# Attention's batch loop written out: a decoder block on one Trainium2 core

**Trace summary.** One profiled execution on the slowest core, in us unless ns is written; L12 is line 12 of the kernel. 1 busy time (PEld: TensorE's weight loads), 2 busy tenths in 40 slices (PEclk: granted clock), 3 DMA queues, 4 the chain that ended last, 5 costly groups with the idle time before them and its releaser, 6 DMA issues. The chain is left out here.

```text
span 1117.1 us, 20227 instructions
## 1 busy us (share of the span) xinstructions
PE 1011.9 (91%) x7320; PEld 708.4 (63%) x7320; DVE 741.3 (66%) x1189; ACT 571.0 (51%) x864; POOL 191.0 (17%) x172
## 2 busy tenths in 40 slices
PE   3989898999698979799868999969999999999998
PEld 3544443444466656556447888758887887887887
DVE  4998998987788969879765888565225333533222
ACT  3857666666796757758435777342222222222221
POOL 2022131322213261322520111120000010000000
PEclk9989899899888969879788999989999999999999
DMA  8024343331725361623344333140002012000001
GB/s 310 18 80 158 134 160 113 113 140 72 246 81 183 130 223 42 223 89 121 135 155 168 123 126 121 48 161 1 12 26 76 1 38 75 1 1 29 9 1 38
DMA packets 53237, 111.12 MB, mean 99 GB/s; under 512 B 5096, under 2 KB 5152, under 8 KB 53152
## 3 DMA queue, kind: packets, MB, share of 16 engines
q1 hardware_dynamic: 50224, 101.47, 26.4%
q0 software_dynamic: 2560, 8.39, 2.2%
q10 hardware_dynamic: 368, 0.05, 0.0%
HBM read 63.50 MB, written 46.40 MB: 98 GB/s over the span
## 5 line engine op out<-in xcount | busy, mean ns | idle before, releaser
L1747 DVE TENSOR_TENSOR ff_r<-ff_relu 128x512 f32<-128x512 f32 x64 | 44.2, 691 | 173.0 <-ACT ff_relu L1678 173.0
L1678 ACT ACTIVATE ff_relu<-work 128x512 f32<-128x512 f32 x64 | 38.4, 599 | 202.3 <-PE work L1822 202.3
L728 PE MATMUL work<-xm,wt 128*128 128x512 f32 x256 | 115.3, 610 | 2.0 <-ACT wt L515 1.2
L728 PE MATMUL scores<-xm,wt 128*128 128x512 f32 x256 | 111.2, 592 | 0.0
L1820 PE MATMUL work<-ff_hT_hi,fc_hi 128*128 128x512 f32 x256 | 101.9, 398 | 2.0 <-DVE pj_lo L1727 1.6
L1785 PE MATMUL scores<-pj_lo,ff_rT_hi 128*128 128x512 f32 x256 | 101.2, 395 | 0.0
L1786 PE MATMUL scores<-pj_hi,ff_rT_lo 128*128 128x512 f32 x256 | 101.2, 395 | 0.0
L1784 PE MATMUL scores<-pj_hi,ff_rT_hi 128*128 128x512 f32 x256 | 101.1, 395 | 0.0
L1821 PE MATMUL work<-ff_hT_lo,fc_hi 128*128 128x512 f32 x256 | 100.5, 393 | 0.0
L1822 PE MATMUL work<-ff_hT_hi,fc_lo 128*128 128x512 f32 x256 | 100.5, 393 | 0.0
L728 PEld LDWEIGHTS work<-xm,wt 128*128 128x128 f32 x256 | 50.1, 198 | 63.7 <-issue 62.4
(11 more groups left out here) (267 smaller groups left out, 2139.4 us busy)
## 6 DMA issues: line engine op xcount, KB each, us to landing
rkvg<-proj_out SPq DMA_DIRECT2D x64, 256.0 KB, 2.1
u_rkv<-rkvg SPq DMA_DIRECT2D x48, 256.0 KB, 4.5
h_sorted<-zeros SPq DMA_DIRECT2D x4, 1280.0 KB, 5.4
ex_h<-h_sorted SPq DMA_DIRECT2D x19, 256.0 KB, 3.2
y_sorted<-ex_y SPq DMA_DIRECT2D x19, 256.0 KB, 2.0
x_in<-in_x SPq DMA_DIRECT2D x4, 1024.0 KB, 5.4
q_w<-in_w_fc SPq DMA_DIRECT2D x8, 512.0 KB, 3.4
fc_deq<-q_y SPq DMA_DIRECT2D x8, 512.0 KB
```

The lines of the kernel that those rows point to most:

```text
L728: mm = t.matmul(banks[oc][:], wt[m][:, ic, o], xm[m][:, ic, :], start=(ic == 0), stop=(ic == G - 1))
```

**Starting point.**

| | us |
|---|---|
| median of three runs | 1118.11 |
| lowest and highest run | 1117.0, 1124.44 |
| the profiled execution's own time | 1118.82 |
| its span in the trace | 1117.1 |
| TensorE busy in the span | 1011.9 |
| VectorE busy in the span | 741.3 |
| ScalarE busy in the span | 571.0 |

**Reference program.**

```python
x = x + time_mix(layernorm(x), ...)      # "attention" in the kernel
x = x + experts(layernorm(x), tokens, ctx, ctx, ctx)   # one of 4 gated MLPs per token
x = x + ffn(layernorm(x), w_fc, w_proj)  # weights quantized by a block search, then relu^2 MLP
```

```python
r, k, v, g = four projections of x mixed with its shifted self; g = silu(g)
for rr, kk, vv in chunks:                # carried over: state
    att = rr @ kk * Wm
    y = att @ vv + rr @ state * wb
    state = ws * state + kk * wkv @ vv
y = (group_norm(y, 32 heads) * ln_g + ln_b) * g
return y @ Wo.T + bo
```

**Change tried.** The loop over the batches becomes a loop of the program that writes the instructions: the string is written out three times on each of the five engines, with `b` a constant in each copy. Order, steps, tiles and semaphores are the same; no branch and no register arithmetic is left in attention, and every wait and every address is a constant.

```diff
@@ -869,7 +869,7 @@
             for kind, i, ahead in script:
                 if ahead:
                     step(-1, 0, kind, i)
-            with eng.Fori(0, B - 1) as b:
+            for b in range(B - 1):
                 for kind, i, ahead in script:
                     step(b, b + 1 if ahead else b, kind, i)
             for kind, i, ahead in script:
```

**Effect.** Faster: a run takes 1.1% less time than it did.

The changed kernel takes 1106.8 us (median of 4 runs, 1103.79 to 1107.88) against 1117.55 (4 runs, 1116.18 to 1124.44) for the kernel before beside it: ratio 0.9885, 95% interval 0.9853 to 0.9917. By the ratio that is 12.9 us faster, by the medians 10.8. The prediction was 1104, 14 us faster, with a range of 1094 to 1114.

What follows compares the result with a forecast made beforehand. VectorE bounds the remainders; TensorE's jumps lengthen the second and third heads. Jumps 14.1 plus register instructions 1.0 minus later heads' extra 1.0 give 14.1 us off 1118.8, 1104.7; the median is 0.7 lower, so 1104, range 1094 to 1114.

Steps and rivals of the forecast that it cites:

- TensorE's jump is the price: Attention's second and third heads: TensorE's two jumps back make them longer than the first head, which is entered straight.
- the jump is not the price: Rival: heads of later batches are long for another reason, such as the scatter; some 1118 us remain; chance 0.05.
- Two jumps at 14.1 us: Second and third heads against the first: removing TensorE's jumps back saves 5.90 and 8.22 us, together 14.1.
- three about equal heads and of 3 to 5 us of idle VectorE: Expected signs in the changed profile: three heads of 18 to 25 us, VectorE idle 3 to 5 us.
- Packets' edges: TensorE's stops at instruction-packet edges fall at other steps; 3.45 us taken for each new head, ends 0 and about 6.6.
- no packet waits: First rival: in straight code all edges of the heads find their packet, heads of 18.4 us; 1093 us; chance 0.13.
- Last head: After the loop: the 1.69 us stop at an edge in `u3` shifts; no change taken, ends -1.7 and +1.7 us.
- Register instructions: VectorE's ALU instructions for waits in the three bodies: removing them gains 1 us in all, ends 0 and 3.8.
- Other engines' packets hidden: SyncE, GpSimd, ScalarE and VectorE need more 8 KB packets for the added code; these were taken as hidden.
- the slower rival: The four other engines wait for 4 to 6 more code packets; 1126 us, between 1119 and 1133; chance 0.07.
- The saving passes on: After attention the experts start at a barrier, nothing there bound to a fixed time, so the saving passes in full.
- Packets behind the loads: Rival: packets wait for the 2 MB loads wherever asked for, heads of 24.9 us; about 1111 us; chance 0.17.

Runs made afterwards that it cites:

- TensorE's part alone: Against the kernel before, attention's loop written out on TensorE only, the other four engines keeping their loop: 1109.35 us, ratio 0.9916.
- the other profile of the changed kernel: The changed kernel timed and profiled a second time with nothing altered, against the kernel before: 1107.51 us, ratio 0.9885.
- the others alone: Against the kernel before, the loop written out on the other four engines only, TensorE keeping its loop: 1117.05 us, ratio 0.9976.
- the kernel with the shifted edges: The changed kernel with 64 always-met waits put on TensorE's stream ahead of attention, of which 32 instructions came: 1107.75 us, ratio 0.9890.
- the kernel with one jump: Against the changed kernel, TensorE loops over the first two batches, jumping back once before the second head; its third body is straight: 1112.23 us, ratio 0.9917.
- turning the loop: Against the changed kernel, TensorE gets a loop beginning at wo1, with one jump, in a remainder; other engines stay written out: 1109.99 us, ratio 0.9943.

**Why the prediction was right, and where it was off.**

**TensorE's jump is the price: right.** TensorE's part alone makes 0.84 of 1.15%, a single jump is worth 8.05 us in one execution, and no branch on line 872 is left. The rival "the jump is not the price" is out. Even with idle DMA engines (share 0.02) TensorE's jump took 3.63 us.

**Two jumps at 14.1 us: the mechanism right, the size not.** The two heads came to 22.82 and 25.35 us, not to the first head's 21.77 each. That is 9.5 us and not 14.1 (10.1 in the other profile of the changed kernel). The second gives 4.85, near the 5.90 of the prediction; the third gives 4.64 of 8.22. The term assumed that the later heads become the first head. They have what the first has not, the scatter and the chain behind it: for that the prediction took off 1 us for both heads, and the third shows VectorE idle for 8.7 us, 5.25 of them by the late gate. The prediction's signs of three about equal heads and of 3 to 5 us of idle VectorE fail as well: the idle time is 4.6, 5.6 and 8.7 us. I had looked for the scatter's effect in VectorE's busy time only, and not in the queue of SyncE behind it. Moving that load brings nothing, though, as the edge in `sc1` is next. So what bounds the third head is the two together.

**Packets' edges: right in kind.** The stops moved with the instruction stream and not with the steps. In the second and third head they come to 2.07 us and to 1.59 + 2.71, around the 3.45 that I took. The rival of no packet waits is refuted for the heads. That the queue of 16 KB packets is TensorE's is shown too: with TensorE alone written out it has 58 packets in place of 61, with the others alone still 61. And the stops lie multiples of 256 instructions apart, where I had counted 250 matmuls and loads. Counted on in steps of 256, 29 edges lie between 330 and 560 us of the changed kernel's first profile, where 29 packets moved; TensorE stops without a releaser at six of them, 0.50 to 2.89 us, and at the other 23 not.

**Last head: mis-sized.** I took 0, with ends of 1.7 either way. The stop of 1.69 us is gone, and the stretch from the last period's start to its `sums1_4` (eight steps behind `err1_3`) is, before and after,

```profile
532.00:558.77 26.77, 21.49 (x292) 12.16 (x285) 20.38 (x27) 13.27 (x22) 12.87 (x12) 0.74 0.34 123
```

```profile
522.02:545.39 23.37, 16.97 (x287) 10.48 (x280) 19.29 (x27) 13.16 (x22) 12.69 (x12) 0.85 0.43 153
```

3.4 us shorter, as it is to `err1_3` itself (21.14 and 17.73 us), and 2.29 of that last until the experts. What I left out is the clock: 0.74 before, 0.85 now, and TensorE busy 16.97 us in place of 21.49. So 4.5 us of TensorE's busy time went with the stop (for 292 and 287 recorded matmuls). In the heads behind the jumps, at clocks of 0.63 and 0.60, that time was 3.7 and 3.5 us above the first head's, and the price taken from whole heads held it; mine for this edge did not. That it could have gone the other way is shown by the kernel with the shifted edges.

**Register instructions, 1.0 us (0 to 3.8):** the others' part is worth 0.24%, 2.7 us, within the bounds. **Other engines' packets hidden: right**; 3 more were fetched, and the kernel with TensorE alone written out is no faster than the changed kernel, so that the slower rival is out. (Its reckoning was loose: at 3.22 us each the gain would go with the fifth packet, not the fourth.) **The saving passes on:** right; the span behind the experts' start took 530.0 us.

**Packets behind the loads:** this rival (1111) was not far off in its number. (That and the 1093 of the first rival leave out the 0.7 us between the profiled execution and the median, which the forecast takes off.) As the price of the heads it is refuted: the straight head of the kernel with one jump had the higher DMA share of the two and was 8.05 us shorter. As a part of a jump's length it stays open: no jump became shorter when `ctx` or the scatter was moved, but neither move left the DMA engines idle, and the one jump of this body that met them idle is the shortest, by 0.4 to 2.6 us. Of what the prediction set against this rival the traces show as much: 26 of those 29 packets of straight code began to move while TensorE was executing matmuls, and in all ten jumps the packet began 1.02 to 3.91 us after the branch had begun.

The sum by what was measured in the two profiles: 0.85 in the first period, 4.38 and 4.80 in the next two, 2.29 to the experts, 12.3 us. It came near the prediction's 14.1 in part by luck: a loss (4.6 us less in two heads) stood against gains that I had not counted (the first and the last head). The 0.85 us of the first period is no gain to count on: in the other profile of the changed kernel 2.3 us are lost there, and the next two periods gain 11.4 in place of 9.2.

**Open:** why the packets of the heads begin to move so late. In the 75 stops a packet took 1.0 us to move and TensorE went on 1.4 us after it had landed (medians), so that the stop of 2.89 us has a packet that began only when TensorE already stood, 0.44 us after. Whether it is held up by other loads is not shown: without `ctx` one stop was shorter and one was not. No version with loads moved beat the changed kernel.

**What to carry to other kernels.**

Price a loop's jump by what stands idle behind it, not by the branch instruction: compare a body entered straight with a body entered by the jump, and add the granted clock (here 0.63 and 0.60 in the heads behind the jumps, 0.78 and 0.80 without them). Before a stage is written out, look at what is queued on the engine ahead of the jump: here a jump of 3.63 us with the matmuls of `wo0` queued ahead of it left TensorE busy throughout. That turning the loop brings as much as writing it out is not shown: here its ratio is 0.9943 against 0.9885. When one wait is taken out of a stretch, follow every chain that ended inside that stretch, the DMA queues' order above all, for the latest of them is the next bound.

**What the runs showed of the hardware.**

In the profile of the kernel before, the branch of line 872 took 40 to 63 ns on four engines, and on TensorE 3997 and 5181 ns where it jumped back and 83 ns where the loop was left. TensorE's nine jumps back in the heads, in five of the profiles, took 4.0 to 6.2 us. The one that lay in a remainder, with no other transfer under way (DMA share 0.02), took 3.63: 1.02 until its 16 KB packet began to move, 1.25 of moving, 1.36 after the landing. TensorE was busy for all of these 3.63 us, with the last matmuls of `sc` and with those of `wo0`, which started every 0.43 us. With `ctx`'s load of 1 MB moved out of the head the two jumps took 5.81 and 5.90 us, at a DMA share of 0.82 and 0.78.

In straight code TensorE stopped as well: of the 75 stops of 1 us and more in the fourteen profiles, 66 are not at a jump, and they took 1.0 to 3.8 us. Each of the 75 ended 1.0 to 1.8 us after a 16 KB packet had landed. In the changed kernel's first profile those stops lie multiples of 256 instructions apart (once with one over), and 32 instructions put in ahead of attention moved the stops of the first and the third head by 16 and 15 matmuls.
